# Reordered splits, decays, norm shift, taps and additions in a Macaron block with a long convolution

## The chip, the cores and the metric

The kernel runs on the 8 cores of one Trainium2 chip. Each core takes one sequence of the batch (1024 tokens of 128 channels) and does the whole block on it; nothing is exchanged. The metric is the device time of the slowest core, in microseconds. One execution was also profiled; the profile shows the slowest core of it, core 0, and its trace holds all eight.

## The reference

For each sequence `x` (1024 x 128):

```
x = x + 0.5 * ffn(layernorm(x))
x = x + mixer(layernorm(x))
x = x + 0.5 * ffn(layernorm(x))

ffn(x):   gelu(x @ ternary(W1).T + b1) @ ternary(W2).T + b2          # 128 -> 512 -> 128
mixer(u): z = rmsnorm(u) * pre_norm_w @ in_proj_w.T                  # 128 -> 384
          x2, x1, v = split(causal depthwise conv of 3 taps of z + short_b)
          h[t] = sum over 16 poles of residues * exp(log_poles * t)
          xv = x1 * v
          y = (causal convolution of xv with h, all 1024 steps, + xv * D_skip) * x2
          y = y @ out_proj_w.T + u
          zm = rmsnorm(y) * post_norm_w
          return y + (gelu(zm @ l1_w.T) * (zm @ l2_w.T)) @ l3_w.T    # 128 -> 2 x 336 -> 128
```

## The kernel before, in words

The 1024 tokens are 8 tiles of 128, worked in 4 blocks `i` of 2 tiles (256 tokens). Every engine has its program written out by hand, in one order, and the engines meet only at semaphores: an instruction behind a waiting one on its engine waits too. So the order of the lines within an engine is what this change is about. Float32 factors are split into a float16 upper part and a float16 rest ("hi" and "lo"), and three float16 products stand for one float32 product.

The stages, in the order of time:

1. The first feed-forward network, block by block, with the ternary weights and the poles' exponentials made beside it.
2. The mixer's projections. For each block TensorE does `project_v(i)`, `mix_transpose(i + 1)`, `project_x1(i)`, `project_x2(i)` (loop at L487). The three taps are folded into the weights of `v` and `x1`, so these take 9 products of 256 columns each: six with the upper part of the transposed input, then a wait for `mix_lo` (L414), then three with the rest (L416). The upper part is made by ScalarE (`mix_split_hi`), the rest by VectorE (`mix_split_lo`, L948). The input of blocks 0 and 1 is normalised by VectorE, that of blocks 2 and 3 by ScalarE (`mix_norm`, L665), which needs `mix_shift` of VectorE (`norm_shift`, L943), which needs a root of GpSimd (`mix_root`, L1203: a power, the line of the helper for all roots). ScalarE clears `t_mat` in eight pieces (L628), the last behind `mix_norm(2)`; it copies `v`, and stores `x2` before its taps.
3. The convolution in chunks of 32 steps. `gate_xv` (L955) makes x1 * v, `transpose_xv` (L961) turns it. 64 products with `v_mat` (L503) give each chunk's states in two groups, 96 products with `t_mat` (L514) the part within a chunk, a scan over chunks (`scan`, L1055, with the decays `decay_c`, L1030) carries the states on, and 96 products with `q_mat` (L528), of two groups, add what earlier chunks give. Between the products with `t_mat` and those with `q_mat` stand four products of ones that nobody reads (`keep_warm`, L452 and L519). The products with `t_mat` wait for `xvT_rest`: the rests of the turned input, blocks 0 to 2 from GpSimd (`split_xvT_lo`, L1231), block 3 from VectorE (L1037). The products with `q_mat` wait for its eight transfers (`place_q`, L290), for both scans, and per group for `state_split` (ScalarE, L758) and `state_rest` (VectorE, L1061).
4. `q_mat` is filled by eight small transfers from `q_pairs`: four of the upper half from SyncE, behind the four of `t_mat` (L319), which wait for the last cleared piece; four of the lower half from ScalarE's queue, two in each of the loop's first two rounds (L739). All wait for `q_ready`, GpSimd's subtraction at L1291.
5. The taps of `x2` are three: ScalarE makes the last (`last_tap`), VectorE adds two for each half of the sequence (`add_taps`, L1047, 512 columns each). `gate_y` needs all of them.
6. `turn_y` (L1075) turns the result back, `gate_y` multiplies by x2, `project_out` projects, `sum_y` adds the residual, a root of GpSimd (`z_root`) and `z_norm` (L1105) normalise, then come the gated feed-forward network (L562 to L576) and, on GpSimd, `add_y` (L1315), the addition of y to the residual `xres`, of which `mixer_add` needs block i's.
7. The second feed-forward network, and the stores.

GpSimd also prepares the weights of stage 6: the scaled `mlpw` (L1296), its upper part (L1299), its rest (L1303), and the root `r_ln` (L1301), from which VectorE makes `ln_shift` (L1033), which ScalarE's `input_norm` needs for `u_sb`.

## Time and profile before

| what | us |
|---|---|
| three runs, median | 82.87 |
| three runs, lowest and highest | 82.68, 83.69 |
| the profiled execution, its own time | 82.55 |
| its span on the slowest core (core 0) | 80.8 |
| span of the fastest core | 78.2 |
| mean granted clock, share of full speed | core 1 0.979, core 6 0.997, the six others 1.000 |
| busy on core 0: PE, DVE, ACT, POOL | 68.5, 64.1, 51.6, 40.7 |

PE is TensorE, DVE is VectorE, ACT is ScalarE, POOL is GpSimd, SP is SyncE. The span reaches from the first to the last instruction of a core; the execution's own time holds 1.75 us more, before and behind it. Busy time is no measure of what bounds the kernel: each engine works in nearly all stages, and the stages have different limits.

### The profile page before, as it was taken

What the parts mean: (1) busy time and instruction counts of PE and PEld (TensorE: products, weight loads), DVE (VectorE), ACT (ScalarE), POOL (GpSimd) and SP (SyncE); (2) the same over time, 40 slices, a digit from 0 to 9 for tenths busy, and PEclk for the clock granted to TensorE, in tenths of its full rate; (3) what the DMA queues carried; (4) which work ended last, traced back from release to release, by engine and by line L of the source; (5) the groups of instructions that cost most, each with busy time, mean ns of one, the idle gap of its engine ahead of it and who ended that gap; (6) DMA issues with size and microseconds to landing.
All of it is one profiled execution on the core that took longest, in us unless ns stands there. A gap on an engine that the chain in (4) does not pass through costs nothing.

```text
span 80.8 us, 2106 instructions; the slowest of 8 cores (78.2 to 80.8 us)
## 1 busy us (share of the span) xinstructions
PE 68.5 (85%) x763; PEld 57.5 (71%) x763; DVE 64.1 (79%) x206; ACT 51.6 (64%) x134; POOL 40.7 (50%) x64
## 2 busy tenths in 40 slices
PE   3957779999999946997899869599989999979960
PEld 2506466899899626886898746399979998759950
DVE  4853998978899795975999589887998988996750
ACT  3987828677999637558959215448242798947700
POOL 5980433956499566979400030951530308794800
PEclk9999999999999999999999999999999999999999
DMA  0799970027100000499100000000000000002121
GB/s 21 139 130 269 409 278 16 0 33 91 16 1 0 17 3 4 73 155 144 22 8 0 8 0 4 0 0 0 0 8 4 0 0 0 0 0 73 65 74 56
DMA packets 12678, 4.29 MB, mean 53 GB/s; under 512 B 10998, under 2 KB 11896, under 8 KB 12668
## 3 DMA queue, kind: packets, MB, share of 16 engines
q1 hardware_dynamic: 11572, 4.02, 22.2%
q10 hardware_dynamic: 1096, 0.14, 1.2%
q8 instruction: 6, 0.10, 0.5%
q14 instruction: 4, 0.03, 0.1%
HBM read 3.07 MB, written 0.56 MB: 45 GB/s over the span
## 4 chain that ended last, share of the span: by engine, by line
PE 46%; DVE 26%; DMA 7%; POOL 5%; ACT 5%; issue 5%; SPq 2%; DVEq 0%; ACTq 0%; POOLq 0%
DMA xres<-x 7%; PE bank L386 5%; PE bank L337 4%; PE bank L576 4%; DVE bn L826 3%; PE banks L514 3%; PE banks L358 3%; POOL r_z L1203 3%; PE banks L359 3%; PE bank L503 3%; PE bank L416 2%; DVE xn L848 2%; DVE h_lo L874 2%; DVE mv L832 2%; PE banks L528 2%
## 5 line engine op out<-in xcount | busy, mean ns | idle before, releaser
L1203 POOL TENSOR_TENSOR rstd<-var,mhalf 128x2 f32<-128x2 f32 x12 | 9.0, 748 | 15.1 <-DVE var L839 12.3
L386 PE MATMUL bank<-w_wide,h 128*128 128x128 f32 x68 | 11.0, 287 | 0.0
L651 ACT ACTIVATE h<-banks,small_in 128x256 f32<-128x256 f32 x19 | 7.9, 484 | 2.9 <-PE banks L359 2.9
L1203 POOL TENSOR_TENSOR r_z<-z_ss,mhalf 128x2 f32<-128x2 f32 x4 | 2.9, 714 | 12.9 <-DVE sq L1096 8.3
L386 PEld LDWEIGHTS bank<-w_wide,h 128*128 128x128 f32 x68 | 9.0, 194 | 0.1
L786 ACT ACTIVATE g<-bank 112x256 f32<-112x256 f32 x12 | 4.6, 383 | 6.2 <-PE bank L564 5.5
L358 PE MATMUL banks<-xnT_hi,w 128*128 128x256 f16 x24 | 7.1, 322 | 1.2 <-DVE w L903 1.0
L452 PE MATMUL bank<-ones_h 128*128 128x256 f16 x32 | 6.9, 368 | 1.3 <-DVE ones_h L965 1.3
L826 DVE BATCH_NORM_STATS2 bn<-xres 128x6 f32<-128x128 f32 x24 | 5.8, 281 | 1.7 <-DMA xres<-x 1.6
L359 PE MATMUL banks<-xnT_lo,w 128*128 128x256 f16 x24 | 7.1, 322 | 0.0
L562 PE MATMUL bank<-zT_hi,l_hi 128*112 128x256 f16 x24 | 6.6, 275 | 0.0
L848 DVE TENSOR_SCALAR xn<-xres,mv,rstd 128x128 f32<-128x128 f32 x16 | 5.8, 406 | 0.9 <-POOL rstd L1203 0.8
L564 PE MATMUL bank<-zT_hi,l_lo 128*112 128x256 f16 x24 | 6.5, 272 | 0.0
L563 PE MATMUL bank<-zT_lo,l_hi 128*112 128x256 f16 x24 | 6.5, 272 | 0.0
L576 PE MATMUL bank<-mlpw,gg 112*128 112x128 f32 x48 | 6.1, 277 | 0.3 <-DVE gg L1119 0.3
L576 PEld LDWEIGHTS bank<-mlpw,gg 112*128 112x128 f32 x48 | 5.7, 192 | 0.6 <-DVE gg L1119 0.6
L452 PEld LDWEIGHTS bank<-ones_h 128*128 128x128 f16 x32 | 3.9, 133 | 2.4 <-DVE ones_h L965 1.3
L337 PE MATMUL bank<-ident,xn 128*128 128x128 f32 x16 | 4.0, 339 | 1.8 <-DVE xn L848 1.8
L412 PE MATMUL bank<-xinT_hi,wk_hi 128*128 128x256 f16 (+1 forms) x24 | 5.4, 266 | 0.0
L413 PE MATMUL bank<-xinT_hi,wk_lo 128*128 128x256 f16 (+1 forms) x24 | 5.4, 265 | 0.0
L1119 DVE TENSOR_TENSOR gg<-bank,g 112x256 f32<-112x256 f32 x12 | 4.9, 418 | 0.6 <-ACT g L786 0.4
L375 PE MATMUL bank<-w,h_hi 128*128 128x128 f16 x30 | 5.3, 220 | 0.1
(171 smaller groups left out, 220.2 us busy)
## 6 DMA issues: line engine op xcount, KB each, us to landing
mlpw<-mlp_w SPq DMA_DIRECT2D x1, 592.0 KB, 8.3
mixw<-mix_w SPq DMA_DIRECT2D x1, 576.0 KB, 6.9
t_mat<-impulse_dram SPq DMA_DIRECT2D x4, 128.0 KB, 4.8
out<-xres SPq DMA_DIRECT2D x3, 128.0 KB, 1.9
xres<-x SPq DMA_DIRECT2D x2, 128.0 KB, 4.3
w_raw<-w1t SPq DMA_DIRECT2D x1, 256.0 KB, 3.7
w_raw<-w2t SPq DMA_DIRECT2D x1, 256.0 KB, 5.8
res_rows<-residue_rows SPq DMA_DIRECT2D x1, 256.0 KB, 6.0
```

What stands on the lines that cost most here:

```text
L337: last = pe.transpose(ps[:, t * P:(t + 1) * P], src[:, t, :], ident[:])
L358: pe.matmul(o, w1[:, cut], xnT_hi[:, n % 2, :], start=True, stop=False)
L359: pe.matmul(o, w1[:, cut], xnT_lo[:, n % 2, :], start=False, stop=True).then_inc(up_done, 1)
L386: pe.matmul(o, h32[:, n % 2, f, cut], w2_wide[:, f - 1 if f else 0, :], start=False, stop=False)
L452: pe.matmul(ps, ones_h[:, 0:P], ones_h[:], start=True, stop=True)
L562: pe.matmul(o, l12_hi[:, m, :], zT_hi[:, i % 2, :], start=True, stop=False)
L563: pe.matmul(o, l12_hi[:, m, :], zT_lo[:, i % 2, :], start=False, stop=False)
L576: last = pe.matmul(o, gg[:, i, f, cut], l3[:, f, :], start=f == 0, stop=f == NG - 1)
L651: act.activation(h32[:, n % 2, f, :], ps, ACT.Gelu, bias=bias).then_inc(gelu_done, 1)
L826: last = dve.bn_stats(bn[:, which, t, :], xres[:, t, :])
L848: last = dve.tensor_scalar(dst[:, t, :], xres[:, tile, :], mv[:, which, tile, 0:1], rstd[:, which, tile:tile + 1], ALU.subtract, ALU.mult)
L1203: return pool.tensor_tensor(dst[:, at], src[:, at], mhalf[:, at], ALU.pow)
```

## The change

Nothing is computed in another way. On VectorE, `mix_split_lo(1)` goes ahead of `norm_shift(2)`; `var_ln` goes behind `norm_shift(3)`, and the decays' copy follows it there; `ln_shift` goes ahead of the last two pieces of `gate_xv`; the first half's second tap goes between the two scans, and both taps of the second half behind the split states; `sum_y(2)` goes ahead of `gate_y(3)`. On GpSimd, the subtraction that makes `q_ready` goes behind `mix_root(3)` and the wait for `shift_ready`; the root `r_ln` goes ahead of the weights' scaling, with a wait for `decay_ready` behind it; `z_root(2)` goes ahead of `add_y(0)`, and `add_y(1)` waits until `z_norm(2)` is done (the value of `z_normed` is then 4). One transfer of `q_mat`'s lower half goes from ScalarE's queue to SyncE's, behind the four that are there, and ScalarE issues one in its first round and two in its second. TensorE leaves out the four products of ones ahead of the products with `q_mat`, and does five instead of four behind them.

```diff
--- before.py
+++ after.py
@@ -321,6 +321,7 @@
             sp.wait_ge(q_ready, 1)
             for q in range(QUADS):
                 place_q(sp, 0, q)
+            place_q(sp, 1, QUADS - 1)
 
             for i in range(NB):
 
@@ -516,7 +517,6 @@
 
             pe.wait_ge(q_placed, 16 * 2 * QUADS)
             pe.wait_ge(scanned, 2)
-            keep_warm(ps_warm, 4)
             for g in range(2):
                 pe.wait_ge(state_split, g + 1)
                 pe.wait_ge(state_rest, g + 1)
@@ -577,7 +577,7 @@
                 last.then_inc(l3_mm, 1)
 
             pe.wait_ge(mlp_w_ready, 1)
-            keep_warm(ps_warm, 4)
+            keep_warm(ps_warm, 5)
             project_out(0)
             project_out(1)
             keep_warm(ps_warm, 3)
@@ -736,9 +736,11 @@
                     act.wait_ge(q_ready, 1)
                 else:
                     split_xvT(i - 2)
-                if i < NB - 1:
-                    place_q(act, 1, 2 * i - 2)
-                    place_q(act, 1, 2 * i - 1)
+                if i == 1:
+                    place_q(act, 1, 0)
+                if i == 2:
+                    place_q(act, 1, 1)
+                    place_q(act, 1, 2)
             split_xvT(NB - 2)
             last_tap(0)
             split_xvT(NB - 1)
@@ -1007,12 +1009,15 @@
             impulse_skip()
             mix_stats(2, lambda: impulse_halves(lambda: None))
             ffn_residual(3)
+            mix_split_lo(1)
             norm_shift(2)
             mix_stats(3)
-            dve.tensor_scalar(var_ln[:], mv[:, MIX, :, 1], LN_EPS, None, ALU.add).then_inc(ln_var, 1)
-            mix_split_lo(1)
             gate_xv(0)
             norm_shift(3)
+            dve.tensor_scalar(var_ln[:], mv[:, MIX, :, 1], LN_EPS, None, ALU.add).then_inc(ln_var, 1)
+            dve.wait_ge(decay_exp, 1)
+            dve.tensor_copy(decay_c[:, :, 1:NC], decay[:].unsqueeze(2).to_broadcast([P, NM, NC - 1]))\
+                .then_inc(decay_ready, 1)
             mix_split_lo(2)
             gate_xv(1)
             transpose_xv(0)
@@ -1020,18 +1025,15 @@
             mix_split_lo(3)
             gate_xv(2)
             transpose_xv(2)
+            dve.wait_ge(ln_rstd, 1)
+            dve.scalar_tensor_tensor(ln_shift[:], mv[:, MIX, :, 0], -1.0, r_ln[:], ALU.mult, ALU.mult)\
+                .then_inc(ln_shift_ready, 1)
 
             for p in range(NB - 1, PIECES):
                 gate_xv(p)
             for p in range(NB - 1, PIECES):
                 transpose_xv(p)
 
-            dve.wait_ge(decay_exp, 1)
-            dve.tensor_copy(decay_c[:, :, 1:NC], decay[:].unsqueeze(2).to_broadcast([P, NM, NC - 1]))\
-                .then_inc(decay_ready, 1)
-            dve.wait_ge(ln_rstd, 1)
-            dve.scalar_tensor_tensor(ln_shift[:], mv[:, MIX, :, 0], -1.0, r_ln[:], ALU.mult, ALU.mult)\
-                .then_inc(ln_shift_ready, 1)
             dve.wait_ge(xvT_split, NB)
             last_at = slice((NB - 1) * NCB, NB * NCB)
             dve.tensor_tensor(xvT_lo[:, :, last_at], xvT[:, :, last_at], xvT_hi[:, :, last_at], ALU.subtract)\
@@ -1061,13 +1063,13 @@
                 dve.scalar_tensor_tensor(state_lo[:, at], state[:, at], 1.0 / STATE_SCALE, state_hi[:, at], ALU.mult,
                                          ALU.subtract).then_inc(state_rest, 1)
 
-            add_taps(0, 1, 0)
+            add_taps(0, 1)
             scan(0)
-            add_taps(1, 1)
+            add_taps(0, 0)
             scan(1)
             state_lo_part(0)
-            add_taps(1, 0)
             state_lo_part(1)
+            add_taps(1, 1, 0)
 
             def turn_y(p):
 
@@ -1143,8 +1145,8 @@
             gate_y(2)
             turn_y(3)
             z_norm(0)
+            sum_y(2)
             gate_y(3)
-            sum_y(2)
             z_split_lo(0)
             sum_y(3)
             turn_y(4)
@@ -1287,18 +1289,19 @@
             link(pool.tensor_scalar(wx2_hi[:], wprime[:, 0:D], 1.0, 1.0, ALU.mult, ALU.mult))
             pool.tensor_tensor(wx2_lo[:], wprime[:, 0:D], wx2_hi[:], ALU.subtract).then_inc(wx2_ready, 1)
             mix_root(2)
+            mix_root(3)
+            pool.wait_ge(shift_ready, 2)
             pool.wait_ge(q_hi, 1)
             pool.tensor_tensor(q_parts[:, :, :, 1], q_all[:, :, :], q_parts[:, :, :, 0], ALU.subtract).then_inc(q_ready, 1)
-            mix_root(3)
-            pool.wait_ge(shift_ready, 2)
-
+
+            pool.wait_ge(ln_var, 1)
+            inverse_root(r_ln, var_ln, slice(0, TILES)).then_inc(ln_rstd, 1)
+            pool.wait_ge(decay_ready, 1)
             pool.wait_ge(mlp_loaded, 16)
             link(pool.tensor_scalar(l12s, l12s, postw, 1.0, ALU.mult, ALU.mult))
 
             l12 = l12s.rearrange("p (m c) -> p m c", m=2 * NG)
             link(pool.tensor_scalar(l12_hi[:], l12, 1.0, 1.0, ALU.mult, ALU.mult))
-            pool.wait_ge(ln_var, 1)
-            inverse_root(r_ln, var_ln, slice(0, TILES)).then_inc(ln_rstd, 1)
             split_xvT_lo(0)
             pool.tensor_tensor(l12_lo[:], l12, l12_hi[:], ALU.subtract).then_inc(mlp_w_ready, 1)
             for i in range(1, NB - 1):
@@ -1317,9 +1320,10 @@
 
             z_root(0)
             z_root(1)
+            z_root(2)
             add_y(0)
+            pool.wait_ge(z_normed, 2 + T4)
             add_y(1)
-            z_root(2)
             add_y(2)
             z_root(3)
             add_y(3)
```

## Rows read from the trace of the kernel before

**Rows 1.** Window, core 0: busy PE, PEld, DVE, ACT, POOL; clock; DMA

```profile
31.00:38.66 7.66, 6.93 (x70) 5.95 (x71) 5.24 (x14) 5.20 (x16) 6.51 (x8) 1.00 0.69 99
```

**Rows 2.** Who waited for whom: total us, times, longest us

```profile
PE bank L416 <- DVE xinT_lo L948: 1.8, 1, 1.8
```

**Rows 3.** Timeline, DVE, 27 to 31 us: start, us, engine, line, work

```profile
28.41 1.22 DVE L943 SCALAR_TENSOR_TENSOR mix_shift<-mv,rstd 128x2 f32<-128x2 f32 x1 [0.50 <-POOL rstd L1203]
30.49 0.42 DVE L948 TENSOR_TENSOR xinT_lo<-bank,xinT_hi 128x256 f16<-128x256 f32 x1
```

**Rows 4.** Timeline, PE, POOL and ACT, 28 to 32 us

```profile
28.86 0.27 PE L413 MATMUL bank<-xinT_hi,wk_lo 128*128 128x256 f16 x1
30.97 0.50 PE L416 MATMUL bank<-xinT_lo,wk_hi 128*128 128x256 f16 x3 [1.84 <-DVE xinT_lo L948]
28.35 1.27 POOL L1291 TENSOR_TENSOR q_pairs<-q_all,q_pairs 128x512 f16<-128x512 f32 x1
29.67 0.88 ACT L665 ACTIVATE xin<-xres,mix_shift,rstd 128x128 f32<-128x128 f32 x2 [2.16 <-DVE mix_shift L943]
30.45 0.61 ACT L628 ACTIVATE t_mat<-ones_f 128x512 f32<-128x512 f32 x1
31.51 0.48 ACT L673 ACTIVATE vt<-bank,small_in 128x256 f32<-128x256 f32 x1 [0.45 <-PE bank L416]
```

**Rows 5.** Timeline, POOL, 31 to 40 us

```profile
33.34 1.65 POOL L1203 TENSOR_TENSOR r_ln<-var_ln,mhalf 128x8 f32<-128x8 f32 x1
38.39 0.91 POOL L1231 TENSOR_TENSOR xvT_lo<-xvT,xvT_hi 128x256 f16<-128x256 f32 x1
```

**Rows 6.** Timeline, DVE, 38 to 46 us

```profile
38.38 0.38 DVE L1030 COPY decay_c<-decay 128x496 f32<-128x496 f32 x1
38.69 0.62 DVE L1033 SCALAR_TENSOR_TENSOR ln_shift<-mv,r_ln 128x8 f32<-128x8 f32 x1
39.58 1.53 DVE L1047 SCALAR_TENSOR_TENSOR x2T<-x_raw,small_in,x2T 128x512 f32<-128x512 f32 x2
41.02 0.68 DVE L1055 TENSOR_TENSOR_SCAN state<-decay_c,bank 128x256 f32<-128x256 f32 x1
45.25 0.51 DVE L1075 STREAM_TRANSPOSE yT<-banks 128x128 f32<-128x128 f32 x2 [1.00 <-PE banks L528]
```

**Rows 7.** Timeline, PE, 38 to 44 us

```profile
38.66 2.06 PE L503 MATMUL bank<-xvT,v_mat 128*64 128x32 f32 x64 [0.73 <-DVE xvT L961]
43.09 0.60 PE L452 MATMUL bank<-ones_h 128*128 128x256 f16 x4
```

**Rows 8.** SP's queue, timeline; then line L290, ns min/median/max, starts

```profile
34.78 4.05 SPq L290 DMA_DIRECT2D q_mat<-q_pairs  x4
L290 SPq DMA_DIRECT2D q_mat<-q_pairs x4: 609/874/1560, 34.8 to 37.3; - x4
DMA to landing us min/median/max: 3.2/4.0/4.9
```

**Rows 9.** Timeline, DVE, POOL and PE, 48 to 53 us

```profile
48.38 0.48 DVE L1105 TENSOR_SCALAR zm<-y_sb,r_z 128x128 f32<-128x128 f32 x2 [0.23 <-POOL r_z L1203]
51.06 1.31 POOL L1315 TENSOR_TENSOR xres<-xres,y_sb 128x256 f32<-128x256 f32 x2
51.12 1.33 DVE L1105 TENSOR_SCALAR zm<-y_sb,r_z 128x128 f32<-128x128 f32 x2 [0.35 <-POOL r_z L1203]
52.52 0.44 PE L337 MATMUL bank<-ident,zm 128*128 128x128 f32 x2 [1.02 <-DVE zm L1105]
```

**Rows 10.** Core 1: a window (as rows 1), PE; then core 0's PE

```profile
31.00:32.00 1.00, 1.00 (x7) 0.67 (x5) 0.28 (x1) 1.00 (x4) 0.92 (x2) 0.50 0.80 127
33.41 0.38 PE L447 MATMUL bank<-xinT_hi,wx_lo 128*128 128x256 f16 x1
30.10 0.74 PE L416 MATMUL bank<-xinT_lo,wk_hi 128*128 128x256 f16 x3 [1.84 <-DVE xinT_lo L948]
...
32.82 0.27 PE L447 MATMUL bank<-xinT_hi,wx_lo 128*128 128x256 f16 x1
```

## The prediction

> **What bounds the kernel now.** I read the windows first, to see where TensorE is dense and where it stands still. From 31.00 to 38.66 us it is busy for 6.93 of 7.66 us [rows 1]: whatever starts that stretch earlier moves everything behind it. The list of waits has one large wait of TensorE just ahead, 1.8 us for `xinT_lo` [rows 2]. The timeline shows why. VectorE is idle from 27.91, waiting for GpSimd's root, starts `norm_shift(2)` at 28.41 and needs 1.22 us for two columns; `mix_split_lo(1)`, for which TensorE waits, runs at 30.49 only [rows 3]. TensorE had done all it could at 28.86 and goes on at 30.97 [rows 4]. `norm_shift(2)` is long because GpSimd's subtraction of q's parts has begun 0.06 us before it and ends at 28.35 + 1.27 = 29.62; `norm_shift` ends at 29.63 [rows 3, 4]. The two share something, and the later one waits for the other's end.
>
> After the dense stretch comes the convolution: state products at 38.66, four products of ones at 43.09 [rows 7], and `turn_y` starts at 45.25, when the last product is done [rows 6]. VectorE idles 1.00 us ahead of it, so TensorE bounds that part. Third, `z_norm(1)` takes 1.33 us from 51.12, where `z_norm(0)` with as much work took 0.48; GpSimd's two `add_y` run from 51.06 to 52.37 beside it, and TensorE waits 1.02 us and starts its transposes at 52.52 [rows 9]. The same pattern again: operations of VectorE on data in SBUF that end with those of GpSimd.
>
> **Part 1, the split ahead of the norm shift.** `mix_split_lo(1)`, 0.42 us, fills the 0.50 us of idle time from 27.91 [rows 3] and ends near 28.3, ahead of TensorE's need at 28.97: 28.86 and one step of 0.11 to 0.12, as three products of L416 take 0.50 where one takes 0.27 [rows 4]. So the stall of 1.84 us goes. What is late next is the chain for block 2. `norm_shift(2)` still waits for its root until 28.41, but has no GpSimd operation beside it, so it should take under 0.2 us (an estimate: two columns) and end near 28.6 instead of 29.63. ScalarE's `mix_norm(2)` then starts at 28.6 instead of 29.67 and the clearing of `t_mat`'s last piece ends at 30.0 instead of 31.06: 1.06 us earlier. The copy of v(1) stood behind a wait of 0.45 for TensorE and started at 31.51 [rows 4]. TensorE now has v(1) done near 29.5, so the copy starts when the clearing ends, at 29.95: 1.56 us earlier. Behind it come the upper part of block 2 and the storing of x2(0), for which TensorE waits ahead of x2(1) and v(2). Meanwhile it does the transposes of block 2 and nine products of x1(1), 1.0 us, up to 30.9, so it loses nothing. v(2) followed the last L447 at 32.82 + 0.11 = 32.93 [rows 10] and comes at 31.35 now. The bounds of this part are 1.06 (the shift of `mix_norm` sets all) and 1.84 (the whole stall). I take 1.57. The rest of the dense stretch is TensorE's own and keeps it: the state products start at 37.1.
>
> **Part 2, GpSimd's order.** The subtraction now starts after `norm_shift(3)`, at about 30.55, and lasts 1.27. Behind it stand the root `r_ln` (1.65 [rows 5]), the weights' scaling and splits and three splits of the turned input. Their sum: GpSimd was busy for 6.51 us of the window from 31.00 to 38.66 [rows 1], and on to 38.39 + 0.91 = 39.30 [rows 5], 7.15 us, of which about 0.3 belong to `mix_root(3)`. With 1.27 that is 8.1 us from 30.55, and with 0.3 for the gaps between them GpSimd is done at about 39.0. Before, it was done at 39.30 and the products with `t_mat` followed the state products at 38.66 + 2.06 = 40.7 [rows 7]. GpSimd thus moves by 0.3 us only while all else moves by 1.57: it becomes the bound of the products with `t_mat`. And the overlap costs: the last split on VectorE and the first tap now fall beside GpSimd's last two splits. What that does stands in the rows: with the decays' copy at 38.38 to 38.76 in between, GpSimd's last split took 0.91 and ended at 39.30, and `ln_shift`, eight columns behind it on VectorE, took 0.62 and ended at 39.31 [rows 5, 6]. If they alternate, GpSimd's splits end near 39.7. So the products with `t_mat` start between 39.1 (no collision) and 39.8 (alternating), 1.6 to 0.9 us earlier than before. I take 39.7, nearer the alternating end, because rows 5 and 6 show just that; the gain falls to 1.0 at this place.
>
> The GPSIMD Engine Reference of the Trainium skill, in its section on the specifications, says that GpSimd's SBUF interfaces are shared with VectorE, and that VectorE's instructions with two SBUF inputs or in a two-port mode contend. By that rule `norm_shift`, the taps, the last split and `z_norm` can collide and `gate_xv`, `scan` and `sum_y`, with one input in PSUM, can't. The rule speaks against this change where it lets the taps meet GpSimd's splits.
>
> The decays' copy and `ln_shift` leave VectorE's way between `transpose_xv(4)` and the last split (starts 38.38 and 39.24 [rows 6]) and fall where it waits for TensorE or ScalarE. Worth 0.25 us at most, as the last split also waits for ScalarE's upper part. If that cover were gone they would cost 0.7. The wait that `ln_shift` adds is for a root done by some 33.7, ahead of its turn at 34.8; behind it stand `gate_xv(3)` and `(4)`.
>
> **Part 3, taps, scans and the ones.** TensorE: four ones take 0.60, of which 0.45 is their steps [rows 7]; the products with `q_mat` follow, and from 43.55 to 45.25 the two groups take 1.7 us with a short wait (at most 0.2, an estimate) between them. Ones and wait go if the states are ready. VectorE: one tap of some 0.75 instead of two (1.53 for the two [rows 6]) stands ahead of `scan(0)`, which now can start near 39.1 to 39.8. From there scan, tap, scan, two splits, each less the 0.08 in which the next overlaps: 0.60 + 0.65 + 0.60 + 0.34 + 0.42 = 2.6 us (scan 0.68 [rows 6], a split of 256 columns as 0.42 [rows 3]), done by 42.4 at the latest; the products with `t_mat` last 43.09 - 40.7 = 2.4 [rows 7] and end near 42.1. So the states are ready about when TensorE comes. The two taps of the second half, 1.5 us, then run beside the 1.5 us of products with `q_mat`; `turn_y` waits for both. Sum up to here: 1.0 + 0.45 less 0.1 for states and taps that are just late. The bounds are 0.9 (states or taps late by 0.5) and 2.05 (no collision: 1.6 + 0.45). I take 1.35: `turn_y` starts at 43.9. The fifth product of ones behind costs 0.11 us beside `turn_y` and `gate_y`: nothing.
>
> **Part 4, the transfers of q.** Before, SyncE's four issues took 4.05 us from 34.78, the last began at 37.3, and landing takes 3.2 to 4.9 us [rows 8]: done between 40.5 and 42.2, with TensorE coming at 43.55. Now the four of `t_mat` start 1.06 us earlier, as the cleared piece does [rows 4], and the fifth of q starts at about 37.8; it lands between 41.0 and 42.7. TensorE needs it at 41.7 to 42.3. I cost it at nothing; at worst 0.6. ScalarE's queue issues its first at about 32.0, when `q_ready` comes, ahead of copying `v(2)` due at 32.5: 0 to 0.2, as v(3)'s products have other cover.
>
> **Part 5, additions and sum.** `z_root(2)` is now ahead of `add_y(0)` and waits for squares that ScalarE ends near 52.0 (an estimate; here and below in times of before), so no `add_y` runs beside `z_norm(1)`. Its 1.33 becomes 0.48 [rows 9], 0.85 less, and TensorE's transposes move from 52.52 to about 51.6. `sum_y(2)` ahead of `gate_y(3)` delays `project_out(3)` by an operation of 256 columns, some 0.35 (0.42 less the overlap [rows 3]); what reaches the gate's products fits under `z_norm(1)`. `z_norm(2)` may meet `add_y(0)`'s end for 0.2. `add_y(1)` and what is behind it have some 3 us (an estimate) until `mixer_add` needs them. Bounds 0.5 and 0.95; I take 0.85. Behind it, TensorE is dense again and nothing absorbs the gain.
>
> **Sum.** 1.35 + 0.85 = 2.2 us. The profiled execution took 82.55 (span 80.8), so it would take 80.35, span 78.6. The median of the runs is 82.87, 0.32 above it; between 80.35 and 80.67 I forecast 80.6. The likeliest case's own range is 1.4 to 3.0 less than 82.87 or 82.55, 79.6 to 81.5. About 2% is what a measurement of this kernel can tell from no change: 81.2.
>
> **Rivals.** (a) GpSimd is the new bound: its queue collides with more of VectorE (last split, first tap, perhaps both taps and `z_norm(2)`), its splits end at 40.4, and nothing but 0.3 of the first gain arrives, with 0.5 from part 5 and 0.3 from the ones. For it: GpSimd has 8 us of work without a gap. Against: VectorE's pieces there are short. 82.55 - 1.1, with 0.3 of the median's offset, gives 81.7. Chance 0.17.
>
> (b) The clock falls, the case on the other side. On core 1 the granted clock was 0.50 in the window 31 to 32, the lower level of 1.2 GHz, after the stall of 1.84 us, and the stretch from L416 to the last L447 took 33.41 - 30.10 = 3.31 us, where core 0 took 32.82 - 30.97 = 1.85 [rows 10]. Now TensorE stands still for 0.7 us ahead of the state products, again for some 0.6 until GpSimd is done, has four products fewer and may wait for q's fifth transfer. If that brings the lower clock, the products with `t_mat` and `q_mat` (2.4 + 1.5 us) take up to twice as long, and the gain of 2.2 becomes a loss of 1.7: 84.4. It decides only if all cores, or the one that ends last, fall. For it: core 1's drop. Against: the largest stall of all goes, the short ones don't reach its length, and six cores show 1.000 even with it. Chance 0.06.
>
> The page on TensorE and its clock gate in the Trainium skill (Part 1) says that the clock follows how busy the array has lately been; the ones were products of that kind. Core 1's fall behind an idle stretch agrees with it.
>
> (c) No collision at all: 2.05 + 0.95 = 3.0 less, 79.7. Chance 0.15. The forecast has 0.62. That the change doesn't do what it says is no case: each line moved is seen in the trace.
>
> **Chances.** Faster by over 2%: the forecast's 0.62 but for 0.05, (c), and none of (a): 0.72. Within 2%: 0.17 of (a) and that 0.05: 0.22. Slower: 0.06. The range 79.6 to 82.0 holds (c), the forecast and most of (a).
>
> **What would show it.** After the change TensorE's L416 near 29 us has no wait on `xinT_lo`; `norm_shift(2)` takes under 0.3 us; the state products start 1.4 to 1.7 us earlier, the products with `t_mat` 0.8 to 1.5; GpSimd's last L1231 ends less than 0.6 us earlier; `turn_y` starts near 43.9; `z_norm(1)` takes about 0.5. It is wrong if TensorE waits for a transfer ahead of L528, if ScalarE's copy of v(2) is late by more than 0.3, or if any core shows a clock under 1.00 between 37 and 46 us.

## The result

Four runs of the changed kernel took 79.85 to 80.48 us, median 80.25; before, on the same chip, 82.68 to 83.69, median 82.78. The ratio is 0.9655, with a 95% interval of 0.9557 to 0.9753: faster, by 2.5 us. This ratio, like those below, compares fast executions alone, so it isn't that of the medians: one of the four, 80.47, counts as slow, and so does a fifth of 81.82, which the median leaves out. The profiled execution took 79.85 us, with a span of 78.1 on its slowest core, now core 7.

Cores reach the same place up to 2.7 us apart, so times of two traces can't be held side by side as they stand. In all that follows I count from the start of `ffn_residual(3)` on VectorE, which is before anything that the change touches, and take the median over the eight cores. Core 0 before has it at 27.49, core 7 after at 28.31.

| us after `ffn_residual(3)` starts | before | after | earlier by | forecast |
|---|---|---|---|---|
| state products start | 11.17 | 9.55 | 1.62 | 1.57 |
| GpSimd ends its last split of xvT | 11.80 | 11.33 | 0.47 | 0.3, or later by collision |
| `scan(0)` starts | 13.53 | 11.80 | 1.73 | - |
| products with `t_mat` start | 13.16 | 11.55 | 1.61 | 1.0 |
| products with `q_mat` start | 16.13 | 14.17 | 1.96 | - |
| products with `q_mat` end | 17.78 | 16.08 | 1.70 | - |
| the last tap ends | 16.43 | 16.07 | 0.36 | - |
| `turn_y(0)` starts | 17.82 | 16.11 | 1.71 | 1.35 |
| from `turn_y(0)` to `mixer_add(0)` | 12.54 | 11.55 | 0.99 | 0.85 |
| from `mixer_add(0)` to the last residual | 19.87 | 19.89 | 0 | 0 |

The two gains, 1.71 and 0.99, make 2.7; the last residual, whose own median over the cores is taken apart, comes 50.24 - 47.79 = 2.45 earlier.

**The stall ahead of v(1)'s last products.** VectorE's timeline on core 7, to be read against [rows 3]:

```profile
28.31 0.42 DVE L882 SCALAR_TENSOR_TENSOR xres<-bank,xres 128x256 f32<-128x256 f32 x1
28.64 0.41 DVE L950 TENSOR_TENSOR xinT_lo<-bank,xinT_hi 128x256 f16<-128x256 f32 x1
29.23 0.16 DVE L945 SCALAR_TENSOR_TENSOR mix_shift<-mv,rstd 128x2 f32<-128x2 f32 x1 [0.17 <-POOL rstd L1205]
```

The split stands where VectorE had idled, and `norm_shift(2)`, with no GpSimd operation beside it, takes 0.16 us instead of 1.22. Two rows of ScalarE and one of TensorE, against [rows 4, 7]:

```profile
29.43 0.88 ACT L665 ACTIVATE xin<-xres,mix_shift,rstd 128x128 f32<-128x128 f32 x2 [1.10 <-DVE mix_shift L945]
30.73 0.45 ACT L673 ACTIVATE vt<-bank,small_in 128x256 f32<-128x256 f32 x1
37.87 2.06 PE L504 MATMUL bank<-xvT,v_mat 128*64 128x32 f32 x64 [0.75 <-DVE xvT L963]
```

After `ffn_residual(3)` started, the copy of v(1) came at 30.73 - 28.31 = 2.42; before, at 31.51 - 27.49 = 4.02: 1.60 earlier, and the state products keep it.

**GpSimd's last splits.** GpSimd's timeline on core 7, against [rows 5], and VectorE's beside it, against [rows 6]:

```profile
31.32 1.45 POOL L1295 TENSOR_TENSOR q_pairs<-q_all,q_pairs 128x512 f16<-128x512 f32 x1 [0.27 <-DVE mix_shift L945]
...
38.14 1.49 POOL L1233 TENSOR_TENSOR xvT_lo<-xvT,xvT_hi 128x256 f16<-128x256 f32 x2
```

```profile
31.56 0.42 DVE L950 TENSOR_TENSOR xinT_lo<-bank,xinT_hi 128x256 f16<-128x256 f32 x1
31.93 0.48 DVE L957 SCALAR_TENSOR_TENSOR xv<-bank,small_in,vt 128x256 f32<-128x256 f32 x1
...
38.22 0.87 DVE L1039 TENSOR_TENSOR xvT_lo<-xvT,xvT_hi 128x256 f16<-128x256 f32 x1 [0.50 <-ACT xvT_hi L682]
39.02 1.16 DVE L1049 SCALAR_TENSOR_TENSOR x2T<-x_raw,small_in,x2T 128x512 f32<-128x512 f32 x1
40.10 0.67 DVE L1057 TENSOR_TENSOR_SCAN state<-decay_c,bank 128x256 f32<-128x256 f32 x1
...
42.84 1.53 DVE L1049 SCALAR_TENSOR_TENSOR x2T<-x_raw,small_in,x2T 128x512 f32<-128x512 f32 x2
44.36 0.51 DVE L1077 STREAM_TRANSPOSE yT<-banks 128x128 f32<-128x128 f32 x2
```

The collision came, but not as forecast. VectorE's last split took 0.87 and its first tap 1.16 (two taps undisturbed take 1.53, one 0.72 to 0.74), while GpSimd's two splits took 1.49, about what they took before (1.53, the last held by the decays' copy) and 0.20 more than where both start ahead of VectorE's (1.29, shown with the last experiment). So VectorE's two instructions gave way by 0.45 and 0.42, GpSimd by 0.2. GpSimd was done at 39.63, ahead of the end of the state products at 37.87 + 2.06 = 39.93, and TensorE went on to `t_mat` without a wait. The GPSIMD Engine Reference of the Trainium skill, in its specifications, says that VectorE's instructions with two SBUF inputs or in a two-port mode contend with GpSimd for the SBUF interfaces. The trace agrees: the split and the tap, with both inputs in SBUF, were held, while the split at 31.56 and `gate_xv(1)` at 31.93, each with an input in PSUM, took 0.42 and 0.48 beside GpSimd's subtraction (31.32 to 32.77), no more than elsewhere (0.41 at 28.64, 0.47 and 0.48 before the change).

**The products with `q_mat`.** TensorE has a new stop in the middle of these, with no engine named as its cause. Its longest is on core 5 (the timeline of TensorE there, and of VectorE):

```profile
41.61 0.17 PE L528 MATMUL banks<-state_lo,q_mat 64*128 64x31 f16 x1 [0.86 <-issue]
```

```profile
42.22 0.51 DVE L1077 STREAM_TRANSPOSE yT<-banks 128x128 f32<-128x128 f32 x2 [0.52 <-PE banks L528]
```

"issue" means that TensorE waited for nothing that the profile shows; `turn_y` waited 0.52 us for it. The experiments come back to it.

**The second gain.** VectorE and GpSimd on core 7, and TensorE's transposes of block 1, against [rows 9]:

```profile
50.15 0.44 DVE L1107 TENSOR_SCALAR zm<-y_sb,r_z 128x128 f32<-128x128 f32 x2
```

```profile
51.14 0.69 POOL L1205 TENSOR_TENSOR r_z<-z_ss,mhalf 128x2 f32<-128x2 f32 x1 [1.11 <-ACT sq L773]
51.80 0.68 POOL L1318 TENSOR_TENSOR xres<-xres,y_sb 128x256 f32<-128x256 f32 x1
```

```profile
48.70 0.71 PE L540 MATMUL bank<-mlpw,yx 128*128 128x128 f32 x4 [0.34 <-DVE yx L1084]
50.65 0.44 PE L338 MATMUL bank<-ident,zm 128*128 128x128 f32 x2
```

`z_norm(1)` takes 0.44 instead of 1.33, and the transposes have no wait of 1.02 ahead of them. The 0.34 ahead of L540 is the price of `sum_y(2)` ahead of `gate_y(3)`.

### The profile page after: what moved, and what is told of

It is laid out like the page before. It is cut to its first block, busy times and chain, and to the rows that moved or that the text cites. A ratio compares the mean times of both kernels' runs of the same rounds, so it can differ in the third digit from the quotient of the medians.

```text
span 78.1 us, 2102 instructions; the slowest of 8 cores (76.0 to 78.1 us)
## 1 busy us (share of the span) xinstructions
PE 68.2 (87%) x760; PEld 57.4 (74%) x760; DVE 62.2 (80%) x206; ACT 51.3 (66%) x134; POOL 40.9 (52%) x64
## 4 chain that ended last, share of the span: by engine, by line
PE 42%; DVE 26%; ACT 9%; DMA 8%; issue 6%; POOL 5%; SPq 2%; DVEq 0%; POOLq 0%
DMA xres<-x 8%; PE bank L387 6%; DVE x2T L1049 4%; PE bank L576 4%; PE banks L359 4%; PE bank L338 3%; PE banks L360 3%; DVE bn L828 3%; PE bank L540 3%; PE bank L562 2%; PE bank L564 2%; PE bank L563 2%; DVE h_lo L876 2%; ACT h L651 2%; POOL rstd L1205 2%
## 5 line engine op out<-in xcount | busy, mean ns | idle before, releaser
L453 PE MATMUL bank<-ones_h 128*128 128x256 f16 x29 | 6.4, 378 | 1.3 <-DVE ones_h L967 1.3
L850 DVE TENSOR_SCALAR xn<-xres,mv,rstd 128x128 f32<-128x128 f32 x16 | 5.3, 375 | 0.9 <-POOL rstd L1205 0.8
L377 PE MATMUL bank<-w,h_lo 128*128 128x128 f16 x30 | 5.3, 219 | 0.0
```

The lines of the kernel that those rows point to most:

```text
L453: pe.matmul(ps, ones_h[:, 0:P], ones_h[:], start=True, stop=True)
```

## The experiments

All marks are as in the table above. Times are medians, ratios are to the kernel before on the same chip, with their 95% intervals; the median of before lay between 82.12 and 82.78 in the different sets.

**One move of two: the split.** From the kernel before:

```diff
+            mix_split_lo(1)
             norm_shift(2)
             mix_stats(3)
             dve.tensor_scalar(var_ln[:], ...).then_inc(ln_var, 1)
-            mix_split_lo(1)
```

> The kernel before, with mix_split_lo(1) ahead of norm_shift(2) and nothing else. My theory: TensorE's stall of 1.84 us ahead of its last three products of v(1) goes, but GpSimd's subtraction still holds norm_shift(2) for 1.2 us, so ScalarE's mix_norm(2) and its chain start as late as before; the state products start only 0.5 us earlier, counted from ffn_residual(3), and the time falls by 0.4 to 0.5 us. Rival: the stall is the loss, and with it gone 1.5 us or more arrive at the state products, whatever norm_shift(2) takes.

82.14 us, ratio 0.9971 (0.9916 to 1.0026), which can't be told from no change. The state products started 0.57 us earlier. On core 4 VectorE's rows are:

```profile
28.06 0.41 DVE L948 TENSOR_TENSOR xinT_lo<-bank,xinT_hi 128x256 f16<-128x256 f32 x1
28.64 1.22 DVE L943 SCALAR_TENSOR_TENSOR mix_shift<-mv,rstd 128x2 f32<-128x2 f32 x1 [0.17 <-POOL rstd L1203]
```

The stall of 1.84 us is gone and two thirds of it come back one step later, as `norm_shift(2)` still takes 1.22 us, on all eight cores, and ScalarE's chain behind it is as late as ever. The rival falls.

**The other move: the subtraction.** From the kernel before:

```diff
             mix_root(2)
-            pool.wait_ge(q_hi, 1)
-            pool.tensor_tensor(q_parts[:, :, :, 1], ...).then_inc(q_ready, 1)
             mix_root(3)
             pool.wait_ge(shift_ready, 2)
+            pool.wait_ge(q_hi, 1)
+            pool.tensor_tensor(q_parts[:, :, :, 1], ...).then_inc(q_ready, 1)
```

> The kernel before, with GpSimd's subtraction of q's parts behind mix_root(3) and the wait for shift_ready, and nothing else. My theory: norm_shift(2) takes 0.16 us, mix_split_lo(1) and TensorE's L416 come 1.05 us earlier and the state products 1.0 us earlier; at turn_y 0.4 to 1.0 of it is left, since GpSimd now ends its splits of xvT at the old time, and the whole time falls by 0.4 to 1.0. Rival: the subtraction has nothing to do with norm_shift's 1.22 us, which stays, and the time is the same or longer because q_ready is later.

81.78 us, ratio 0.9924 (0.9880 to 0.9967). State products 1.05 us earlier, `turn_y` 0.77: as my theory had it. With the subtraction gone from beside it, `norm_shift(2)` takes a fraction of its 1.22 (core 5):

```profile
28.32 0.16 DVE L943 SCALAR_TENSOR_TENSOR mix_shift<-mv,rstd 128x2 f32<-128x2 f32 x1 [0.50 <-POOL rstd L1203]
```

**Both moves**, the two diffs together.

> The kernel before with both moves, the split ahead and the subtraction later. My theory: they are more than their sum at the state products, which start 1.6 us earlier; at turn_y 0.7 to 1.1 us arrive, because the decays' copy, ln_shift and two taps now stand beside GpSimd's last splits ahead of the first scan; the time falls by 0.7 to 1.1 us. Rival: the 1.6 us arrive whole at turn_y and at the end, and what the change does later in the convolution brings nothing.

81.11 us, ratio 0.9869 (0.9794 to 0.9943). `turn_y` came 0.96 us earlier, within what I expected, and so did the last residual; the median fell by 1.4 us, more than the 0.7 to 1.1 expected, and no mark accounts for the rest. But the state products came only 1.31 earlier, not 1.6, and that is less than the sum of the two alone, 1.62: "more than their sum" was wrong. What held back the rest shows below, with the transfers.

**GpSimd's additions back.** From the changed kernel:

```diff
             z_root(1)
-            z_root(2)
             add_y(0)
-            pool.wait_ge(z_normed, 2 + T4)
             add_y(1)
+            z_root(2)
             add_y(2)
```

> The changed kernel with add_y(0), add_y(1) ahead of z_root(2) again and no wait for z_normed. My theory: z_norm(1) takes 1.33 us again, TensorE waits 0.8 to 1.0 us ahead of its transposes of block 1, and the time is 0.85 to 1.0 us above the changed kernel's, near 81.2. Rival: the gate's products have slack, and the time is within 0.3 us of the changed kernel's.

81.42 us, ratio 0.9897 (0.9771 to 1.0022). On core 7 `z_norm(1)` and TensorE's transposes behind it are:

```profile
49.04 1.25 DVE L1107 TENSOR_SCALAR zm<-y_sb,r_z 128x128 f32<-128x128 f32 x2
50.35 0.44 PE L338 MATMUL bank<-ident,zm 128*128 128x128 f32 x2 [0.67 <-DVE zm L1107]
```

From `turn_y` to `mixer_add(0)` it is 12.37 us: 0.82 of the second gain hangs on the additions' place. The rival of slack falls. The median is 1.2 us above the changed kernel's; for what it has beyond these 0.82 this run shows no cause.

**The ones back.** From the changed kernel:

```diff
             pe.wait_ge(scanned, 2)
+            keep_warm(ps_warm, 4)
             for g in range(2):
```

> The changed kernel with the four products of ones ahead of the products with q_mat again (and five behind). In the changed kernel these products now pause in their middle, for nothing that the profile shows, for 0.3 to 0.6 us on most cores, and VectorE's last tap ends when they do. My theory now: the pause is the supply of TensorE's instructions, which fall behind when nothing slower stands between the short products; with the ones back it shrinks by as much as the ones take, turn_y starts within 0.15 us of the changed kernel's 16.1 us after ffn_residual(3), and the time is the same. Rival, my prediction's step: the ones are on TensorE's path, turn_y starts 0.45 us later, and so does the end.

79.98 us, ratio 0.9712 (0.9631 to 0.9793). q's products start 0.31 us later (14.48), `turn_y` 0.10 later (16.21). So the four products weren't worth 0.45 us at `turn_y`, and 0.10 can't be told from nothing: two more kernels that run the changed program up to there, without the ones (the additions back, and `gate_y(3)` first), have `turn_y` at 16.24 and 16.22. The table counts the products ahead of the stop, core by core: the idle time ahead of the next product if it is over 0.07 us, and, in the last two columns, when the transfer of kind "instruction" ahead of the stop had landed and when the product behind the stop's place started. All times but the idle time are after `ffn_residual(3)`; the kernel with one wait for both groups is told below.

```
                      core   first q product   idle, after how many of 96   landed   goes on
changed kernel        0      14.17             0.45 @63                     14.22    15.57
                      1      14.18             none                         13.80    15.15
                      2      14.18             0.11 @63                     13.84    15.23
                      3      14.17             0.59 @63                     14.20    15.71
                      4      14.18             0.38 @63                     14.25    15.51
                      5      14.17             0.86 @63                     14.42    15.98
                      6      14.17             0.38 @63                     14.24    15.49
                      7      14.16             0.32 @63                     14.09    15.44
ones back             1      14.49             0.30 @59                     14.20    15.70
                      4      14.48             0.34 @59                     14.19    15.74
                      6      14.48             0.41 @59                     14.23    15.81
                      0      14.49             none                         13.77    15.24
both groups waited    0-7    14.76             none                         13.61 to 14.18
```

With four products put in ahead, the stop stands four products earlier: it is at a fixed place of TensorE's program, not at a product that needs something. And how long it lasts goes with the landing. That is what a late supply of instructions looks like.

**Taps back.** From the changed kernel:

```diff
-            add_taps(0, 1)
+            add_taps(0, 1, 0)
             scan(0)
-            add_taps(0, 0)
+            add_taps(1, 1)
             scan(1)
             state_lo_part(0)
+            add_taps(1, 0)
             state_lo_part(1)
-            add_taps(1, 1, 0)
```

> The changed kernel with the taps in their old order (both of the first half ahead of scan(0), the others between). My theory: scan(0) starts 0.7 to 1.1 us later, the second group's state_rest is ready near 15.7 us after ffn_residual(3), and turn_y starts 0.4 us later (16.5), the time 0.3 to 0.5 us longer. Rival: TensorE sets turn_y, and nothing changes.

81.31 us, ratio 0.9887 (0.9797 to 0.9976). That is 1.1 us above the changed kernel's median, and 1.9 by the two ratios: more than twice what I expected either way. `scan(0)` came 0.78 later as expected, `turn_y` 0.71 later where I expected 0.4, and from `turn_y` to `mixer_add(0)` took 12.56 us instead of 11.55, though nothing there was changed. TensorE on core 0, and the windows behind it (busy us of PE, PEld, DVE, ACT, POOL, then the clock):

```profile
40.70 0.20 PE L528 MATMUL banks<-state_hi,q_mat 64*128 64x31 f16 x2 [0.85 <-DVE state_lo L1063]
```

```profile
43.00:44.00 1.00, 0.87 (x7) 0.63 (x5) 0.88 (x4) 0.00 (x0) 0.00 (x0) 0.80 0.06 16
44.00:45.00 1.00, 1.00 (x5) 0.44 (x4) 0.73 (x3) 0.40 (x2) 0.00 (x0) 0.50 0.00 0
...
46.00:47.00 1.00, 1.00 (x6) 0.79 (x5) 0.68 (x3) 0.00 (x0) 0.05 (x1) 0.50 0.00 0
47.00:48.00 1.00, 0.56 (x4) 0.39 (x4) 0.96 (x4) 0.98 (x6) 0.00 (x0) 0.99 0.00 0
```

TensorE stood still for 0.85 us and again for 0.23 between the groups, and on core 0 the granted clock fell to 0.50, 1.2 GHz, from 44 to 47 us. All eight cores show a mean clock of 0.957 to 0.979; their falls begin between 15.3 and 21.8 us after `ffn_residual(3)`. So the order of the taps pays twice: the states are ready when TensorE comes, and TensorE's clock falls on fewer cores, as the counts at the end of this document show.

**Taps back, with the ones.** The last two diffs together.

> The changed kernel with the taps in their old order and the four ones ahead of the products with q_mat as well. With the old taps and no ones, TensorE stood still for 0.85 us ahead of q's products, every core's granted clock then fell to 0.50 from about 44 to 47 us, and from turn_y to mixer_add(0) took 12.56 instead of 11.55 us. My theory: the four ones fill that wait, the clock stays at 1.00, turn_y starts 16.5 to 16.8 us after ffn_residual(3) (the states are late either way), the stretch to mixer_add(0) is 11.55 again, and the time is 0.9 to 1.1 us below the 81.31 without ones. Rival: the fall of the clock has another cause, it stays, and the ones add up to 0.45 us.

80.81 us, ratio 0.9855 (0.9783 to 0.9927). That is 0.5 us below the same without ones by the medians and 0.3 by the ratios, with intervals that overlap, where I expected 0.9 to 1.1. By the marks of the two profiles `turn_y` comes 0.05 earlier and `mixer_add(0)` 0.42 earlier (29.00 instead of 29.42 after `ffn_residual(3)`). Four cores kept their clock (0.998 to 1.000), and there from `turn_y` to `mixer_add(0)` took 11.55 us; the four others (0.976 to 0.978) took 12.90 to 12.98. So a fall of the clock in this stretch costs some 1.4 us. The ones cover part of a long wait, and only on some cores: "the clock stays at 1.00" was too much.

**Decays and shift back.** From the changed kernel, both instructions go behind `transpose_xv(4)`, and GpSimd's wait for them goes:

```diff
             for p in range(NB - 1, PIECES):
                 transpose_xv(p)
+            dve.tensor_copy(decay_c[:, :, 1:NC], ...).then_inc(decay_ready, 1)
+            dve.scalar_tensor_tensor(ln_shift[:], ...).then_inc(ln_shift_ready, 1)
             dve.wait_ge(xvT_split, NB)
```

> The changed kernel with the decays' copy and ln_shift behind transpose_xv(4) again (and without GpSimd's wait for decay_ready). My theory: both stand beside GpSimd's last splits on VectorE's way to the last split, ln_shift is held by GpSimd, scan(0) starts 0.4 to 0.8 us later and turn_y 0.3 to 0.7 later. Rival, my prediction's bound: at most 0.25, since the last split waits for ScalarE anyway.

One run, 80.36 us. `scan(0)` 0.07 us later, `turn_y` 0.09 later, at 16.20, which is within the 16.11 to 16.24 of the three traces of the changed program. My new theory falls, the bound of the prediction (0.25) holds: VectorE waits there for ScalarE's upper part anyway.

**q's lower half on ScalarE's queue.** From the changed kernel:

```diff
-            place_q(sp, 1, QUADS - 1)
...
-                if i == 1:
-                    place_q(act, 1, 0)
-                if i == 2:
-                    place_q(act, 1, 1)
-                    place_q(act, 1, 2)
+                if i < NB - 1:
+                    place_q(act, 1, 2 * i - 2)
+                    place_q(act, 1, 2 * i - 1)
```

> The changed kernel with q's lower half all on ScalarE's queue again, two issues in each of the first two rounds. The move of both halves of part 1 alone brought the state products 1.31 us earlier, the changed kernel 1.62. My theory: the 0.3 between them is the second issue of 0.65 us ahead of the copy of v(2) on ScalarE; here the state products start 0.3 us later (9.85 instead of 9.55 us after ffn_residual(3)), and turn_y 0.1 to 0.3 later. Rival: the 0.3 comes from elsewhere on VectorE, and the state products start as in the changed kernel.

One run, 79.43 us, which says nothing by itself beside 79.85 to 80.48. The state products started 0.49 us later (10.04), against 0.3 expected, and `turn_y` 0.12 to 0.25 later (16.36, against 16.11 to 16.24). The copy of v(2) on ScalarE starts at 6.00, in the changed kernel at 5.35 and with the two moves alone at 5.81. That is the rest which the two moves alone didn't bring: once the stall is gone, the copy of v(2) stands behind two issues instead of one.

**`gate_y(3)` first.** From the changed kernel, `sum_y(2)` goes behind `gate_y(3)` again.

> The changed kernel with gate_y(3) ahead of sum_y(2) again. In the changed kernel TensorE waits 0.34 us for gate_y(3) ahead of project_out(3). My theory: this wait goes, but z_norm(1) still waits for its root, so the transposes of block 1 come at most 0.1 us earlier and the time is the same within 0.2 us. Rival: the order of sum_y(2) carries part of the second gain, and mixer_add(0) comes 0.2 us or more later after turn_y than the changed kernel's 11.55.

79.06 us, ratio 0.9663 (0.9589 to 0.9736), the same as the changed kernel. From `turn_y` to `mixer_add(0)` took 11.68 instead of 11.55: `sum_y(2)` first is worth 0.13 us, in spite of TensorE's wait of 0.34, so neither my theory (no loss) nor the rival (0.2 or more) had the size. With the 0.82 of the additions that makes 0.95 of the 0.99.

**One wait for both groups.** From the changed kernel:

```diff
-                pe.wait_ge(state_split, g + 1)
-                pe.wait_ge(state_rest, g + 1)
+                pe.wait_ge(state_split, 2)
+                pe.wait_ge(state_rest, 2)
```

> The changed kernel, in which TensorE waits for both groups' split states ahead of the first product with q_mat, so that these start 0.4 us later with nothing put in between (14.6 instead of 14.17 us after ffn_residual(3)). My theory, the supply of instructions: the pause in the middle shrinks by as much, from first to last product takes 1.5 us or less instead of 1.91, and the last ends within 0.1 us of the changed kernel's 16.08. Rival: the pause is a wait at a fixed place of the program, the stretch stays at 1.9 and the last product ends 0.4 us later, turn_y too.

One run, 79.91 us. The products start at 14.76 and end at 16.13, in 1.37 us instead of 1.91, with no stop on any core: starting 0.6 us later costs 0.05 at their end. The rival, a pause that stays whenever its place is reached, falls. Three cores show a mean clock of 0.976 to 0.978, no more than in some executions of the changed kernel, so one run doesn't tell whether this wait costs clock.

**A version that goes on.** From the changed kernel:

```diff
             mix_root(2)
+            pool.wait_ge(shift_ready, 1)
+            pool.wait_ge(mlp_loaded, 16)
+            link(pool.tensor_scalar(l12s, l12s, postw, 1.0, ALU.mult, ALU.mult))
             mix_root(3)
...
-            pool.wait_ge(mlp_loaded, 16)
-            link(pool.tensor_scalar(l12s, l12s, postw, 1.0, ALU.mult, ALU.mult))
...
             z_root(3)
+            pool.wait_ge(z_normed, 3 + T4)
             add_y(3)
```

> A version meant to be better: the changed kernel with GpSimd's scaling of the gate's weights (0.82 us) in its idle time between mix_root(2) and mix_root(3), behind a wait for the first shift, and with add_y(3) behind a wait for z_norm(3). My theory: GpSimd ends its splits of xvT 0.8 us earlier, the first tap isn't held any more and taps end 0.4 us earlier, but turn_y moves by 0.1 at most since TensorE's products end as before; z_norm(3) takes 0.48 instead of 0.90 and mixer_add(0) comes 0.3 to 0.4 us earlier after turn_y; the time is 0.3 to 0.5 us below the changed kernel's, 79.8. Rival: TensorE is dense there and mixer_add(0) has slack, and the time is the same.

78.82 us, ratio 0.9612 (0.9563 to 0.9662) beside 0.9655 for the changed kernel. The intervals overlap, but the marks don't leave it open: GpSimd's splits end 0.97 us earlier, `scan(0)` starts 0.57 earlier, `turn_y` comes at 15.77, 0.34 earlier and more than the 0.1 expected, `mixer_add(0)` 11.13 after it, 0.42 less, and the last residual 0.66 us earlier. VectorE and GpSimd on core 6:

```profile
36.55 0.74 DVE L1049 SCALAR_TENSOR_TENSOR x2T<-x_raw,small_in,x2T 128x512 f32<-128x512 f32 x1
...
54.30 0.48 DVE L1107 TENSOR_SCALAR zm<-y_sb,r_z 128x128 f32<-128x128 f32 x2
```

```profile
27.17 0.83 POOL L1294 TENSOR_SCALAR mlpw<-mlpw,small_in 128x672 f32<-128x672 f32 x1 [0.30 <-DVE mix_shift L945]
...
35.06 1.29 POOL L1233 TENSOR_TENSOR xvT_lo<-xvT,xvT_hi 128x256 f16<-128x256 f32 x2
```

The first tap isn't held any more (0.74), nor is `z_norm(3)` (0.48). The products with q end 0.35 earlier though they start only 0.13 earlier. TensorE still stops after 63 products on four cores, for 0.29 to 0.77 us, and not on the four others; the instruction transfers had landed at 13.82 in the median, in the changed kernel at 14.21, which is enough for the rest of the 0.35. The landing varies from core to core and from run to run, and one profile of each kernel doesn't tell whether these 0.4 us are the change's or luck's. The 0.42 of `z_norm(3)` is clear of that.

## Why the prediction was right, and where it was not

The forecast was 80.6 us and 2.2 us less; it came to 80.25 and 2.5 us less. By its steps:

- **Part 1** was right in mechanism. The stall, its cause (GpSimd's subtraction holding `norm_shift(2)`) and what is late next (ScalarE's chain) are shown by the two moves alone, 0.57 and 1.05 us at the state products. Its size, 1.57 forecast and 1.62 measured, holds for the whole change only: both moves together gave 1.31, and the rest needed the issue that left ScalarE's queue (part 4).
- **Part 2** missed. It took "GpSimd becomes the bound of the products with `t_mat`", alternating with VectorE, which left 1.0 us. GpSimd lost 0.2 us only and was done 0.3 us before TensorE came. The products with `t_mat` started 1.61 us earlier. VectorE paid instead, 0.87 us in two instructions, and had slack for it: with the first tap not held, in the last experiment, the products with `q_mat` started only 0.13 earlier. One half of that part was right, that the decays' copy and `ln_shift` are worth 0.25 at most: 0.09.
- **Part 3** had its term for the ones, 0.45, mis-sized: 0.10 at most, and nothing that can be told. The path ahead of `turn_y` has two ends that come together, VectorE's last tap (16.07) and TensorE's last product (16.08), and TensorE's new stop gives the ones' time back. The two misses go against each other: 1.61 for `t_mat`, with 0.35 for the earlier start of q's products behind them, less 0.26 for their longer run (1.91 instead of 1.65), is 1.70, where the forecast had 1.0, 0.45 and -0.1. That 80.6 came as near to 80.25 as it did is in part luck.
- **Part 4** had the transfers to SyncE right: no wait for them shows. But it costed ScalarE's queue at 0 to 0.2 us and didn't see what moving one issue off it is worth once the stall is gone: 0.49 at the state products, 0.12 to 0.25 at `turn_y`.
- **Part 5** was right in mechanism. The size, 0.85 with bounds to 0.95, came to 0.99: 0.82 from the additions and 0.13 from `sum_y(2)`, which I had taken for a small cost.
- **The rivals.** Of (a), the collision came and held VectorE more than GpSimd. Rival (b), the falling clock, didn't come in the profiled execution (no core under 0.996), but it did in others: of the changed kernel's five executions two have no core under 0.996 (79.85 and 80.03 us), and the three others have two, four and six cores at 0.954 to 0.978 (80.47, 80.48 and 81.82 us). The traces of two variants show where: cores 2 and 6 with the additions back and core 2 with the decays back fell to 0.50 at 43.1 to 44.6 us of their traces, between the 37 and 46 us where the prediction would have taken a fall for a sign of being wrong. None cost the 3.9 us of (b), for which the chance of 0.06 was; the smaller fall on some cores, which came in three executions of five, stands in no case of the prediction. The page TensorE: Matmul & The Clock Gate of the Trainium skill (Part 1) has the clock follow how busy the array has lately been; that more cores fell with idle time ahead of q's products than with the ones there, as counted below, agrees with it.

## What to carry to other kernels

When an instruction of a few columns takes a microsecond, look at what GpSimd runs beside it: both of `norm_shift(2)` and `z_norm(1)` ended with GpSimd's operation, and moving one of the two away gave the time back. When a stall is taken away, follow every chain that met there, DMA issues on the queue of an engine that computes included; what is late next sets the gain (0.57 of 1.84 us in the first experiment). Filler products are priced by taking them out with the wait they cover both present and gone: here they were worth nothing that could be told with the taps in their new order, and their absence cost 0.42 us at `mixer_add(0)` with the old one. Look at the clock of every core in every execution, not of the profiled one alone.

## What the runs showed of the hardware that was not expected

**A stop at a fixed place of TensorE's program.** Products of 31 columns with half the rows start in pairs, 6 ns apart, and 96 of them with their 96 weight loads take 1.37 us where nothing interrupts. In the changed kernel TensorE stops after 63 for up to 0.86 us with nothing to wait for; four products put in ahead move the stop to 59, and reaching the place 0.6 us later makes it vanish. The DMA view of the cores shows transfers of kind "instruction", 0.02 MB each, one of which starts 12.7 to 13.5 us after `ffn_residual(3)` and the next at 16.2 to 17.1. The runtime page of the Trainium skill (Runtime: NRT & Kernel Launch, Instruction fetch mechanics) says that an engine's instructions are fetched in blocks of 16 KiB, 256 instructions, while the ones before are executed. The transfers' size and the fixed place agree with that. So does their landing: in the eight kernels with the taps in their new order, on each of the 45 of 64 cores where TensorE stopped, it went on 1.25 to 1.60 us after the transfer had landed, and a later landing came with a later start (correlation 0.96); on the 19 others it came to the place 1.29 us or more after the landing. That is strong evidence that the stop is a wait for such a block. What fills the 1.4 us between landing and start stays open.

**Who gives way.** GpSimd's last two splits took 1.49 us beside VectorE's split and tap, and 1.29 where both had started ahead of it; VectorE's two were held for 0.45 and 0.42. Before the change one of GpSimd's had taken 0.91 behind VectorE's copy of the decays, and `ln_shift` 0.62 behind that [rows 5, 6]. Each side lost to the other. In all these cases (GpSimd's second split started at 38.77 after the change), and in those of `norm_shift(2)` and `z_norm(1)` [rows 3, 4, 9], the one that was held is the one that had started later, if only by 0.01 us.

**How often the clock falls, and what it costs.** In every trace here a core whose mean clock is under 0.99 spent some 3 to 7 us at 1.2 GHz. Counted over all executions, with those of before on the chips of the experiments:

| kernel | cores under 0.99 |
|---|---|
| before, 37 executions | 28 of 296 |
| changed, 5 executions | 12 of 40 |
| changed, ones back | 4 of 32 |
| old taps, no ones | 31 of 32 |
| old taps, with ones | 12 of 32 |
| changed, `gate_y(3)` first | 0 of 32 |
| changed, additions back | 11 of 32 |
| the version that goes on | 8 of 48 |

The old taps without ones, with TensorE idle for 0.85 us ahead of q's products, stand out: nearly every core falls. Among the kernels with the new taps the counts differ more between those with the same program up to `turn_y` (0, 11 and 12 cores) than the ones (4) can stand out from, so what the ones do for the clock there isn't shown. In the traces of the changed kernel's variants the falls begin either at 15.3 to 17.9 us after `ffn_residual(3)`, 0.3 to 3 us behind the idle time at q's products, or at 20.6 to 22.1, behind waits of 0.81 and 0.33 us among the products of stage 6. A later one alone costs 1.35 to 1.45 us between `turn_y` and `mixer_add(0)`, a core with an earlier one loses 0.5 to 1.9. A long stop alone doesn't decide it: with the additions back, core 3 stopped for 1.44 us and kept its clock, and cores 2 and 6, with 1.06 and 1.13, lost it.
